# Twelve slot buffers for six in the expert stage, and five banks of residual products held back in the last stage

## The diff under test

LANES becomes 12. The ring gets six more buffers, with memory of their own, and six more load semaphores, so that the load of tile j waits for the stores of tile j - 12. In the last stage PE waits, ahead of the fourth bank (n = 3), for the stores of all result rows, so that the residual products of three banks are issued as before and those of five banks after the stores.

```diff
-LANES = 6
+LANES = 12
@@
         xt = ([pair_of_rows(t, "p k n -> p (k n)") for t in kvT] + [pair_of_rows(t, "p a r -> p (a r)") for t in oT]
-              + [pair_of_rows(t, "p a r -> p (a r)") for t in onrm])
+              + [pair_of_rows(t, "p a r -> p (a r)") for t in onrm]
+              + [sb(f"xt{p}", [P, 2, ROW])[:] for p in range(LANES - 6)])
@@
-            slot_ld2 slot_ld3 slot_ld4 slot_ld5 xT_mm ...
+            slot_ld2 slot_ld3 slot_ld4 slot_ld5 slot_ld6 ... slot_ld11 xT_mm ...
@@
             for n, bank in enumerate(banks):
                 pe.wait_ge(*free[n // 2])
+                if n == 3:
+                    for lane in range(4):
+                        pe.wait_ge(s[f"res_st{lane}"], 32 * len(range(lane, ST, 4)))
                 for k in range(4):
                     pe.matmul(bank[:, k * P:(k + 1) * P], T[:, 4 * n + k, :], ident, start=(k == 0), stop=False)
```

More of the change, by code:

```diff
@@ L360, in hybrid_block @@
             row_st0 row_st1 cend_ok cnt_mm cnt_ok tab tab_ok pad_st pad2_st slot_ld0 slot_ld1
-            slot_ld2 slot_ld3 slot_ld4 slot_ld5 xT_mm xT_ok Ae_ok gate_mm val_mm sg_ok gT_ok
+            slot_ld2 slot_ld3 slot_ld4 slot_ld5 slot_ld6 slot_ld7 slot_ld8 slot_ld9 slot_ld10 slot_ld11 xT_mm xT_ok Ae_ok gate_mm val_mm sg_ok gT_ok
             y_mm yb_ok ys_ok b2_ld res_st0 res_st1 res_st2 res_st3 sum fin_mm fin_ok out_st
```

## The program it belongs to

```python
probs = softmax(x @ router_w + router_b)          # 8 experts
topk_p, topk_i = top_k(probs, 2)                  # each token goes to 2 experts
h = x @ w1[e] + b1[e]                             # 128 -> 256
gated = silu(h @ wg[e] + bg[e]) * (h @ wv[e] + bv[e])
y = gated @ w2[e] + b2[e]                         # 256 -> 128
out = t + sum over the two experts of gate * y    # t: the residual tokens
```

## The kernel as it stood

| | us |
|---|---|
| median of 3 runs | 502.95 |
| lowest and highest | 501.46, 508.21 |
| the profiled execution, whole time | 502.02 |
| its span in the profile | 500.1 |

### Its profile

How to read it: one execution, slowest core, us unless ns; L and a number is a source line. 1 busy time by engine, 2 the same in 40 slices (tenths; PEclk the granted TensorE clock), 3 DMA queues, 4 the chain that set the end, 5 groups by cost and what they waited for, 6 DMA issues and landing times.

```text
span 500.1 us, 10372 instructions
## 1 busy us (share of the span) xinstructions
PE 396.8 (79%) x2676; PEld 291.4 (58%) x2676; DVE 300.5 (60%) x1063; ACT 264.7 (53%) x661; POOL 225.0 (45%) x315
## 2 busy tenths in 40 slices
PE   0899899999999999997787710787878787876867
PEld 0466566756666666655454410677767777666767
DVE  3424657677999999999987654234333334334413
ACT  1236476767888888887645510344434444334503
POOL 6013223135666666666645553045444445445520
PEclk9999999889999999999988755789888989889997
DMA  8525635532444443344400014222221222221159
GB/s 301 185 81 166 185 103 145 141 109 72 118 119 117 117 111 105 93 119 112 114 24 22 29 38 117 55 63 64 65 63 57 62 76 63 65 64 55 54 174 350
DMA packets 43212, 52.20 MB, mean 104 GB/s; under 512 B 8208, under 2 KB 35760, under 8 KB 43024
## 3 DMA queue, kind: packets, MB, share of 16 engines
q1 hardware_dynamic: 38208, 40.97, 28.5%
q0 software_dynamic: 4544, 9.38, 5.9%
q10 hardware_dynamic: 416, 1.33, 0.9%
HBM read 33.70 MB, written 19.76 MB: 107 GB/s over the span
## 4 chain that ended last, share of the span: by engine, by line
PE 41%; DVE 14%; DMA 13%; issue 10%; ACT 10%; SPq 5%; POOL 3%; ACTq 1%; DVEq 1%; POOLq 0%
PE MX L1102 4%; PE EX L1112 4%; PE EX L1316 3%; PE PV L1124 3%; PE W L1268 3%; PE W L1283 3%; ACT prob L584 2%; PE W L1249 2%; DMA kvT<-slots 2%; POOL res L571 2%; DMA res<-ys,oT 2%; DMA res<-ys,kvT 2%; DVE mneg L885 2%; DMA oT<-slots 2%; DVE gT L1055 2%
## 5 line engine op out<-in xcount | busy, mean ns | idle before, releaser
L885 DVE TENSOR_REDUCE mneg<-MX 128x2 f32<-128x512 f32 x128 | 85.3, 684 | 5.3 <-PE MX L1102 3.4
L584 ACT ACTIVATE prob<-EX 128x512 f32<-128x512 f32 x128 | 71.6, 597 | 17.5 <-PE EX L1112 16.4
L510 POOL DMA_INDIRECT slots<-rows,dest x64 | 63.3, 989 | 28.0 <-DVE dest L874 13.8
L1047 DVE COPY Ae<-A 128x512 f32 x39 | 17.7, 455 | 84.3 <-PE PV L1316 47.2
L1102 PE MATMUL MX<-kst,qst 96*128 96x256 bf16 (+1 forms) x256 | 50.7, 281 | 4.7 <-DVE mneg L885 4.3
L1112 PE MATMUL EX<-qst,kst 99*128 99x256 bf16 (+1 forms) x256 | 47.9, 283 | 4.5 <-ACT prob L584 3.3
L571 POOL DMA_INDIRECT res<-ys,kvT x28 | 26.9, 959 | 50.4 <-ACT ys L736 46.1
L1326 PEld LDWEIGHTS W<-w2s,gT 128*128 128x128 f32 x312 | 44.3, 206 | 6.7 <-issue 3.9
L720 ACT COPY xT<-MX 128x256 f32<-128x256 f32 x39 | 14.3, 367 | 62.4 <-PE PV L1316 25.8
L1326 PE MATMUL W<-w2s,gT 128*128 x312 | 44.2, 288 | 3.1 <-DVE gT L1055 1.6
L1316 PE MATMUL EX<-xT,Ae 128*128 128x256 f32 x156 | 44.3, 411 | 0.0
(11 more groups left out here) (177 smaller groups left out, 866.9 us busy)
## 6 DMA issues: line engine op xcount, KB each, us to landing
qk_parts<-parts SPq DMA_DIRECT2D x16, 384.0 KB, 2.8
qst<-qk_parts SPq DMA_DIRECT2D x16, 192.0 KB
kst<-qk_parts SPq DMA_DIRECT2D x16, 192.0 KB
X<-in_x SPq DMA_DIRECT2D x4, 512.0 KB, 7.7
wgv<-in_wg SPq DMA_DIRECT2D x8, 256.0 KB, 3.1
wgv<-in_wv SPq DMA_DIRECT2D x8, 256.0 KB, 3.3
qst<-qk_parts SPq DMA_DIRECT2D x16, 128.0 KB
kst<-qk_parts SPq DMA_DIRECT2D x16, 128.0 KB
```

The source lines that it names most:

```text
L510: pool.indirect_dma_start(out=slots, out_offset=bass.IndirectOffsetOnAxis(ap=dest[q][:, n, k:k + 1], axis=0), in_=rows[q][:, n, k, :], in_ ...
L584: act.activation(prob[:, h, :, :], EX[h % 2][:], ACT.Exp, scale=SCALE).then_inc(s["ex_ok"], 1)
L885: dve.tensor_reduce(mneg[p][:, 2 * pair:2 * pair + 2, k], MX[c % 2][:], AX.X, ALU.max, negate=True).then_inc(s["mx_ok"], 1)
```

## On the chip

The edit saved 8.7% of the run time.

The changed kernel takes 464.73 us in the median of 4 runs (459.57 to 467.69), the kernel before 504.25 us in the median of its 4 runs by then. The ratio is 0.913, with a 95% interval from 0.901 to 0.925. Two of the four runs of the changed kernel (467.57 and 467.69) fell into a slower state of the chip and are left out of the ratio; the two medians alone would give 0.922. The profiled execution took 461.88 us, with a span of 460.0 us, for 502.02 and 500.1 before. The forecast was 462.0 us with a range from 458 to 469.

A forecast was written before the change was run, and what follows sets the result against it. Loads waiting for stores in the six-buffer ring were taken to bound the expert stage. Lanes gain 39.6 us and the hold back 0.3, so 39.9 us off the profiled 502.02 gives 462.1 us, range 458 to 469.

The forecast's parts named there:

- The bound before: Expert stage: loads wait for stores; each turn of 13.2 us advances only three tiles despite six buffers, 11 times.
- nine tiles, 26 us, against a turn of 13.2 us: Expert stage, twelve lanes: loads run nine tiles ahead, some 26 us, covering the 13.2 us from transposes to newly loaded rows.
- The rate of the loop: Expert stage without load waits: the loop through ACT and DVE sets 2.98 us a tile, 98.3 us for 33 tiles.
- the 15 intervals without an idle ACT: Copies into xT before the change, taken to measure the loop: 2.88 to 3.26 us, median 2.93, mean 2.98.
- priced as a rival, 3.26 us: Expert stage: stalls formerly hidden by load waits make 3.26 us a tile, 471.3 us; 12 in 100 for 468 and above.
- the case: Expert stage: the clock keeps falling although loads are there, 5.6 us a tile at half clock, 549 us; 2 in 100.
- The hold back: Last stage: five banks of residual products moved behind the stores gain 0.3 us, at worst lose up to 1.6 us.
- spell of half clock: Last stage: after some 3.2 us idle, half clock costs the five banks 1.7 us, ending 0.5 us after the first sum.
- the lag that it stands on: End of the last stage before: PE ends at 496.87 us, 1.5 us after the last sum is ready at 495.36.
- busy row of PE: Expert stage after: PE asked for 2.84 of 2.98 us a tile, 95% busy, with the clock at full.
- POOL had 64 us of 95.6: Expert stage: ys buffers or POOL become the bound, say 3.8 us a tile and 489 us; 2 in 100.
- SP ran ahead: Expert stage: lanes do nothing because SP can't issue ahead or memory is late, 502 us; 2 in 100.

The follow-up runs named there:

- yb in halves: Changed kernel with DVE making yb in two halves, each with its own signal: 461.0 us median, 93.74 us for the 33 tiles.
- 1: Changed kernel without the hold back, so twelve lanes only: 461.1 us median, ratio 0.918 to the kernel before.
- 8: Changed kernel without the hold back, plus 42 unread identity products on PE ahead of the expert stage: 466.7 us median.
- 2: Kernel before with the hold back added and six lanes kept: 503.0 us median, ratio 0.991 to the kernel before.
- 3: Changed kernel with seven lanes for twelve: 468.3 us median, ratio 0.930.
- 4: Changed kernel with eight lanes for twelve: 464.6 us median, ratio 0.922.
- 7: Changed kernel, hold back kept, last stage loading only the first of each token's two results: 457.0 us in one run, last stage 16.84 us.
- 10: Changed kernel with yb made in two halves and 32 unread identity products on PE ahead of the expert stage: 464.4 us median.
- 11: Changed kernel run again without any edit: 461.6 us median, ratio 0.922.
- 12: Kernel before with the hold back added and six lanes kept, run again with more runs: 505.5 us median, ratio 1.005.
- kernel 5: Changed kernel with DVE making yb of tile j - 1 ahead of gT of tile j: 465.8 us median, 97.01 us for the 33 tiles.

## Afterwards

### Why the prediction was right

**The bound before.** The wait of loads for stores, with three tiles a turn, was read rightly. Lanes alone give all of the gain, and eight lanes as much as twelve, which a count of tiles beyond the three explains and a count of buffers doesn't. The prediction set nine tiles, 26 us, against a turn of 13.2 us, which was ample: five tiles, 14.4 us, were enough, and four, 11.6 us, not quite.

**The rate of the loop.** 2.98 us a tile was forecast, 95.57 / 33 = 2.90 us was measured: 39.6 us of gain for 42.4. The loop was the right one (the chain, and yb in halves). The size was off because I took the mean of the 15 intervals without an idle ACT as the loop's own. Of the stalls in them only one came back, at 3.24 us. The interval of the earlier trace rows that I priced as a rival, 3.26 us, is this one: it stands between the copies of tiles 16 and 17 before and after, and in all repeats of the changed kernel. So it comes with the place in the program and occurs once. The other intervals over 3.0 us did not come back once the waits were gone, so they belonged to the waits; the median of 2.93 us would have left them out.

**The clock.** Full from tile 5 on. The prediction weighed the Trainium skill (TensorE: Matmul & The Clock Gate, "A second HAM failure mode: psum-queue depth-cycling") against the attention stretch at 1.00 and gave the case 2 in 100. The trace sides against that case here: over 95.57 us with a change of bank every 0.2 to 0.9 us the clock was 1.00 throughout. The half clock was worth about 12 to 14 of the 42 us. The sum did contain this, as its 2.98 us came from tiles at full clock, but it never stood there as a term of its own.

**The hold back.** The size of the last stage's change was right, that is, small: 0.3 us forecast, and 0.1 us in the profiled execution, though over all profiles it can't be told from nothing. Its spell of half clock came, at 2.7 us (7.4 for 4.7) for the forecast 1.7, so that the five banks ended 1.7 us behind the first sum and not within 1 us of it. PE caught up in time all the same. The 0.3 us itself is off by rounding: 494.76 + 1.9 is 496.66 and not 496.6, which leaves 0.2. And the lag that it stands on comes and goes, since kernels 1 and 8 have none without any hold back. What the prediction did not see is that the hold back only moves the spell. With half the loads both orders gave 16.85 us.

**The total.** 42.6 us were gained in the stages for a forecast of 39.9, and 2.5 us of it were hidden in the profiled execution by the start of the expert stage, 2.5 us later than in the kernel before. That the forecast met the profiled 461.88 us to 0.2 us is thus partly luck; the start wanders by up to 8 us between executions, and the median of the four runs, 464.73, is 2.7 us above the forecast and inside its range. The busy row of PE, forecast at 95%, shows 99.9%, since it counts its short pauses. The rivals are out: the clock held, there were no further stalls but one, POOL had 64 us of 95.6, and SP ran ahead.

### What to carry to other kernels

In a ring of buffers, count only the tiles that lie beyond those which a missing load holds back, and compare that time with the turn from store to load: six buffers gave three tiles and cost 42 us, eight gave five and were enough. When the wait is gone, look for the closed loop through half-idle engines: here it lay 0.05 us a tile above PE's own work, and an instruction split in two, so that the next engine starts earlier, removed it, while a swap of order made the stage slower. Measure such steps in the stage, not in the whole time.

### What the runs showed of the hardware

In nine profiles of the hold back PE was idle for 3.13 to 3.23 us ahead of the fourth bank (after, 2, 3, 4, 7, 9, 10, 11, 12), and in each of them half clock followed, at once or within the next bank (1.92 us a bank for 0.96). In the tenth, kernel 5, it was idle for 1.67 us there and the clock stayed at 1.00. With six lanes half clock came after 7, 4 and 7 of 11 long waits for loads (before, 2, 12); in the kernel before these waits were 1.94 to 2.95 us long, the shortest with half clock behind it and one of 2.40 us without. With seven lanes, waits of PE up to 1.7 us left the clock at 1.00 for 102.53 us. Half clock also came where PE had been busy for 9.8 of the 14.8 us before, in two groups and with idle times of 0.7 to 1.8 us (kernel 10: 1.91 us for the gate products of the first tile, 1.03 at full clock). Pauses of PE of about 0.05 us a tile (2.89 for 2.84) had no such effect over 95 us.

With the clock full, one and the same expert stage repeats to within 0.12 us between executions (95.51 to 95.63 in seven profiles, those with twelve or eight lanes and the order of the changed kernel), while with clock changes in it the same stage varied by 3 us (135.12 to 138.12 in three).
